# Experts' products of a decoder: tokens as stationary operand, weights as rounded high and low parts made on chip

## What was changed

Inner columns now move and tokens are stationary. The experts are cut into eight groups of four (384 inner columns); gate and up of a group are six fp32r matmuls each (two halves of the contraction by three passes) of 384 columns, with tokens on the outputs' partitions. The routing weight is then a value for each partition and expert, and VectorE multiplies by it, broadcast; the spreading matrix, its transfer and its products are gone. The hidden values are transposed in three 128x128 blocks, split into a high part (ScalarE) and a low part (VectorE), and multiplied by the split down weights in nine fp32r matmuls of 256 columns. The 24 weight chunks of 128x768 are each split on chip: ScalarE copies the high part, GpSimd subtracts for most low parts, and VectorE does so for six. Eight chunks are split ahead of the stage, in places given below, and the other sixteen inside it, into homes of chunks already used. Each group has a transfer of its own, the first three issued between ring chunks.

```diff
@@ -170,9 +141,10 @@
 class Splits:
-    def __init__(self, nc, stack, sem, ring):
+    def __init__(self, st, sem, ring):
         self.ring = ring
-        self.slots = [stack.enter_context(nc.sbuf_tensor(f"split{s}", [P, 2, SLOT], F32R)) for s in range(SPLITS)]
+        self.slots = [st.rounded[:, 2 * s * SLOT:2 * (s + 1) * SLOT].rearrange("p (m n) -> p m n", m=2)
+                      for s in range(SPLITS)]
...
         fold.scalar_fold_keys(act, 1)
+        for i in range(3):
+            st.expert_weights.scalar(act, i)
         fold.scalar_turn(act, 1)
...
         fold.scalar_project(act, 3)
+        for i in range(3, 8):
+            st.expert_weights.scalar(act, i)
         act.wait_ge(mixed_done, 1)
...
         pool.tensor_tensor(heads(12, 2), heads(12, 2), heads(14, 2), ALU.add).then_inc(vprod_pool, 1)
+        for i in range(3):
+            st.expert_weights.subtract(pool, i)
         n.gpsimd(pool)
...
@@ -1677,6 +1655,9 @@
         n.vector(dve)
     def gpsimd(pool):
+        pool.wait_ge(before.x_ready, before.end)
+        for i in range(3, 8):
+            st.expert_weights.subtract(pool, i)
         n.gpsimd(pool)
     return Programs(tensor, scalar, vector, gpsimd), n
...
+GROUPS = EXPERTS // GROUP
+WIDTH = GROUP * INNER
+TURNS = WIDTH // P
+CHUNK = DC * WIDTH
+EARLY_GROUPS = 3
+EARLY_CHUNKS = 8
+USED = (0, 1, 3, 4, 6, 7, 2, 9, 10, 5, 12, 13, 8, 15, 16, 11)
+SPLIT = (9, 10, 8, 12, 13, 11, 15, 16, 14, 18, 19, 17, 21, 22, 20, 23)
+class ExpertWeights:
+    def __init__(self, st, sem, src, early_free, late_free):
+        self.st, self.src, self.free = st, src, (early_free, late_free)
+        ring = st.ring
+        self.loaded = [(st.xT_loaded, 2 * 16), (st.ctx_loaded, 2 * 16), (st.x_loaded, 3 * 16)]
+        self.last_read = {}
+        for g in range(EARLY_GROUPS, GROUPS):
+            s = (len(ring.chunks) + g - EARLY_GROUPS) % SLOTS
+            self.loaded.append((ring.loaded[s], 16 * (ring.loads[s] + 1)))
+            self.last_read[g] = ring.read[s]
+        self.gate_done, self.up_done, self.down_done = (sem(f"ex_{x}") for x in ("gate_done", "up_done", "down_done"))
+        self.vector_done = sem("ex_w_vector_done")
+        self.home = {i: i for i in range(EARLY_CHUNKS)}
+        for i, last in zip(SPLIT, USED):
+            self.home[i] = self.home[last]
+        order = tuple(range(EARLY_CHUNKS)) + SPLIT
+        by_vector = [i for i in SPLIT if i % 3 == 2]
+        self.hi_count = {i: len(st.splits.chunks) + n + 1 for n, i in enumerate(order)}
+        self.lo_arrival = {i: (st.splits.lo_ready, len(st.splits.chunks) + n + 1)
+                           for n, i in enumerate(i for i in order if i not in by_vector)}
+        self.lo_arrival.update({i: (self.vector_done, n + 1) for n, i in enumerate(by_vector)})
+    def group(self, g):
+        area, at = (self.st.area_b, g) if g < EARLY_GROUPS else (self.st.area_a, g - EARLY_GROUPS)
+        return area.whole[:, 3 * CHUNK * at:3 * CHUNK * (at + 1)]
+    def fetch(self, sp, g):
+        sp.wait_ge(*self.free[g >= EARLY_GROUPS])
+        if g in self.last_read:
+            sp.wait_ge(*self.last_read[g])
+        sp.dma_start(self.group(g), self.src[g]).then_inc(self.loaded[g][0], 16)
+    def raw(self, i):
+        return self.group(i // 3)[:, i % 3 * CHUNK:(i % 3 + 1) * CHUNK]
+    def part(self, i, m):
+        at = (2 * self.home[i] + m) * CHUNK
+        return self.st.rounded[:, at:at + CHUNK]
+    def parts(self, i, count):
+        return [self.part(i, m).rearrange("p (a n) -> p a n", a=count) for m in range(2)]
+    def scalar(self, act, i):
+        act.wait_ge(*self.loaded[i // 3])
+        if i == 0:
+            for free in self.st.splits.free:
+                act.wait_ge(*free)
+        if i in SPLIT:
+            last = USED[SPLIT.index(i)]
+            act.wait_ge((self.gate_done, self.up_done, self.down_done)[last % 3], last // 3 + 1)
+        act.activation(self.part(i, 0), self.raw(i), ACT.Copy).then_inc(self.st.splits.hi_ready, 1)
+    def subtract(self, engine, i):
+        engine.wait_ge(self.st.splits.hi_ready, self.hi_count[i])
+        engine.tensor_tensor(self.part(i, 1), self.raw(i), self.part(i, 0),
+                             ALU.subtract).then_inc(self.lo_arrival[i][0], 1)
+    def arrival(self, i):
+        return self.lo_arrival[i]
...
+        pe.wait_ge(st.xs_lo, 1 + TILES + 1)
+        def project(g):
+            for i, bank, done, read in ((3 * g, gate, gate_done, silu_ready), (3 * g + 1, up, up_done, gated_ready)):
+                pe.wait_ge(*weight.arrival(i))
+                if g >= 2:
+                    pe.wait_ge(read, g - 1)
+                w = weight.parts(i, DC)
+                for c, k, m, first, end in passes():
+                    last = pe.matmul(bank[g % 2][:, 0:WIDTH], xs[:, k, c, :], w[m][:, c, :], start=first, stop=end)
+                last.then_inc(done, 1)
+        def turn(g):
+            pe.wait_ge(hidden_ready, g + 1)
+            for j in range(TURNS):
+                last = pe.transpose(turnbank[g % 2][:, tile_cols(j)], flat(hidden[g % 2])[:, tile_cols(j)],
+                                    st.ident[:])
+            last.then_inc(hidden_turned, 1)
         def down(g):
-            pe.wait_ge(hidden_ready, g + 1)
-            for j in range(GROUP):
-                f = GROUP * g + j
-                w = expert_weights(f, 3, DM)
-                last = pe.matmul(out[:, 0:DM], hidden[g % 2][:, j, :], w[:, 2, :], start=f == 0, stop=f == FTILES - 1)
+            i = 3 * g + 2
+            pe.wait_ge(*weight.arrival(i))
+            pe.wait_ge(hiddenT_lo, g + 1)
+            w = weight.parts(i, TURNS)
+            for j in range(TURNS):
+                for k, m in PASSES:
+                    last = pe.matmul(out[:, 0:DM], hiddenT[g % 2][:, k, j, :], w[m][:, j, :],
+                                     start=g == j == k == m == 0, stop=g == GROUPS - 1 and j == TURNS - 1 and k == 1)
             last.then_inc(down_done if g < GROUPS - 1 else n.out_ready, 1)
-        for g in range(GROUPS + 1):
-            if g < GROUPS:
-                if g >= 2:
-                    pe.wait_ge(silu_ready, g - 1)
-                project(g, 0, gate[g % 2], gate_done)
-                if g >= 2:
-                    pe.wait_ge(gated_ready, g - 1)
-                project(g, 1, up[g % 2], up_done)
-                if g == 0:
-                    pe.wait_ge(parts_ready, 1)
-                    pe.matmul(partsbank[0:PARTS * EXPERTS, 0:P], parts[:, :, :].rearrange("p r e -> p (r e)"),
-                              st.identb, start=True, stop=True).then_inc(parts_turned, 1)
-                    pe.wait_ge(partsT_ready, 1)
-                spread_weights(g)
+        project(0)
+        for g in range(GROUPS - 1):
+            project(g + 1)
+            turn(g)
             if g:
                 down(g - 1)
+        turn(GROUPS - 1)
+        down(GROUPS - 2)
+        down(GROUPS - 1)
     def scalar(act):
         before.scalar(act)
+        act.activation(xs[:, 0, :, :], before.turned_columns(0), ACT.Copy).then_inc(st.xs_hi, 1)
         act.wait_ge(less_max, 1)
         act.activation(weights, weights, ACT.Exp).then_inc(exp_ready, 1)
-        for g in range(GROUPS):
+        def silus(g):
             act.wait_ge(gate_done, g + 1)
             if g >= 2:
                 act.wait_ge(gated_ready, g - 1)
-            act.activation(silu[g % 2][:, :, :].rearrange("p j n -> p (j n)"), gate[g % 2][:, :],
-                           ACT.Silu).then_inc(silu_ready, 1)
-            if g == 0:
-                act.wait_ge(parts_turned, 1)
-                act.activation(partsT[:, :], partsbank[0:PARTS * EXPERTS, 0:P], ACT.Copy).then_inc(partsT_ready, 1)
+            act.activation(flat(silu[g % 2]), gate[g % 2][:, 0:WIDTH], ACT.Silu).then_inc(silu_ready, 1)
+        def keep_hidden(g):
+            act.wait_ge(hidden_turned, g + 1)
+            if g >= 2:
+                act.wait_ge(down_done, g - 1)
+            act.activation(hiddenT[g % 2][:, 0, :, :], turned_hidden(g), ACT.Copy).then_inc(hiddenT_hi, 1)
+        first = ((9, 10), (8,), (11,), (16,), (19,), (22,), (), ())
+        second = ((), (12, 13), (15,), (14, 18), (17, 21), (20, 23), (), ())
+        for g in range(GROUPS):
+            silus(g)
+            for i in first[g]:
+                weight.scalar(act, i)
+            if g:
+                keep_hidden(g - 1)
+            for i in second[g]:
+                weight.scalar(act, i)
+        keep_hidden(GROUPS - 1)
...
+        def subtract_hidden(g):
+            dve.wait_ge(hiddenT_hi, g + 1)
+            dve.tensor_tensor(hiddenT[g % 2][:, 1, :, :], turned_hidden(g), hiddenT[g % 2][:, 0, :, :],
+                              ALU.subtract).then_inc(hiddenT_lo, 1)
+        dve.wait_ge(st.xs_hi, 2)
+        dve.tensor_tensor(xs[:, 1, :, :], before.turned_columns(0), xs[:, 0, :, :], ALU.subtract).then_inc(st.xs_lo, 1)
...
         for g in range(GROUPS):
             s = g % 2
```

(105 more changed lines are left out.)

6 lines of the change are left out of this document (removed).

## The computation

```python
logits = x @ gate_w.T                      # 32 experts
masked_w = softmax over the top 8, zeros elsewhere
g = einsum('th,eih->tei', x, w_gate_proj)  # h = 256, i = 96
u = einsum('th,eih->tei', x, w_up_proj)
h = silu(g) * u * masked_w[:, :, None]
out = einsum('tei,ehi->th', h, w_down_proj)
```

## Baseline

| what | value |
|---|---|
| median of 3 runs | 259.0 us (257.64 to 275.53) |
| the profiled execution's own time | 257.67 us |
| its span on the slowest core | 255.7 us (cores 252.4 to 255.7) |
| TensorE matmul busy | 230.7 us, 90% |
| VectorE, ScalarE, GpSimd busy | 145.1, 116.7, 70.8 us |
| GpSimd subtraction for a low part, 128x1024 (L200) | 2380 ns each |
| 10 us stretch 170 to 180: VectorE, ScalarE, GpSimd busy | 9.86, 1.36, 8.29 us |
| the same, 190 to 200 | 5.50, 4.06, 1.93 us |
| TensorE from 222 to 250 | busy 28.00 of 28.00 us, granted clock 1.00 |

### Its profile

The page is one execution under the profiler, slowest core; times in us unless marked ns, Lnnn a source line. Parts: engine busy times, 40 slices in busy tenths (PEclk is TensorE's granted clock), DMA queues, the critical chain, the costliest instruction groups (busy, mean ns, idle before and its releaser), DMA issues.

```text
span 255.7 us, 4218 instructions; the slowest of 8 cores (252.4 to 255.7 us)
## 1 busy us (share of the span) xinstructions
PE 230.7 (90%) x1471; PEld 182.2 (71%) x1474; DVE 145.1 (57%) x418; ACT 116.7 (46%) x397; POOL 70.8 (28%) x51
## 2 busy tenths in 40 slices
PE   5799999999999999899768897899888878999992
PEld 1577999999996658788535554478557655999991
DVE  0177767677657774676545776259794372522322
ACT  2155646546553355888833577340553461410000
POOL 1066655644706533421303000048040000000000
PEclk9589999999999999999999999999999999999998
DMA  5998996762322400490004200228299699300000
GB/s 102 340 290 289 264 293 209 164 202 105 144 86 82 163 1 4 155 368 13 3 0 164 82 3 3 82 82 316 83 309 328 240 353 330 142 3 0 3 0 21
DMA packets 11205, 37.19 MB, mean 145 GB/s; under 512 B 2000, under 2 KB 2896, under 8 KB 11056
## 3 DMA queue, kind: packets, MB, share of 16 engines
q1 hardware_dynamic: 11184, 36.92, 44.7%
HBM read 36.78 MB, written 0.13 MB: 144 GB/s over the span
## 4 chain that ended last, share of the span: by engine, by line
PE 66%; issue 17%; DVE 8%; ACT 5%; DMA 2%; POOL 1%; POOLq 0%; SPq 0%; ACTq 0%; DVEq 0%
PE bank L388 8%; PE banks4to L444 5%; PE bank L732 4%; PE bank L397 3%; PE banks4to L413 3%; PE banks4to L1258 3%; PE banks4to L1401 3%; PE banks4to L433 3%; PE bank L384 2%; PE banks4to L1232 2%; PE banks4to L748 2%; DMA ring<-in_sa_qk 2%; PE banks4to L1417 2%; PE banks4to L422 2%; PE bank L1267 2%
## 5 line engine op out<-in xcount | busy, mean ns | idle before, releaser
L200 POOL TENSOR_TENSOR split<-ring,split 128x1024 fp32r<-128x1024 f32 x18 | 42.8, 2380 | 45.1 <-DVE split L195 45.1
L291 POOL TENSOR_TENSOR rstd<-vareps,minus_half 128x1 f32<-128x1 f32 x8 | 4.6, 578 | 96.6 <-DVE vareps L272 96.6
L388 PE MATMUL bank<-xs,split 128*128 128x256 f32 x168 | 24.9, 297 | 0.0
L388 PEld LDWEIGHTS bank<-xs,split 128*128 128x128 f32 x168 | 22.0, 189 | 0.7
L506 ACT ACTIVATE area_a<-area_a 128x128 f32<-128x128 f32 (+1 forms) x32 | 14.3, 449 | 10.2 <-DVE area_a L543 10.2
L513 ACT ACTIVATE area_a<-banks4to 128x384 f32<-128x384 f32 x16 | 7.9, 491 | 20.2 <-PE banks4to L422 20.0
L1810 DVE TENSOR_TENSOR area_c<-area_c,banks4to 128x512 f32<-128x512 f32 x6 | 4.1, 689 | 20.1 <-PE banks4to L1735 20.1
L444 PEld LDWEIGHTS banks4to<-split,sa_zs 128*128 128x128 f32 x96 | 12.9, 190 | 3.0 <-DVE sa_zs L563 0.9
L444 PE MATMUL banks4to<-split,sa_zs 128*128 128x256 f32 x96 | 14.4, 286 | 0.4 <-DVE sa_zs L563 0.4
L920 POOL TENSOR_TENSOR area_b<-area_b,minus_half 128x4 f32<-128x4 f32 x8 | 8.1, 1010 | 21.6 <-DVE area_b L871 21.5
L1779 ACT ACTIVATE area_c<-bank 128x512 f32<-128x512 f32 x6 | 3.6, 598 | 22.3 <-PE bank L1735 22.2
(11 more groups left out here) (248 smaller groups left out, 557.9 us busy)
## 6 DMA issues: line engine op xcount, KB each, us to landing
area_a<-in_ex_w SPq DMA_DIRECT2D x1, 5376.0 KB, 19.9
ring<-in_fa_wqo SPq DMA_DIRECT2D x8, 512.0 KB, 6.2
area_b<-in_ex_w SPq DMA_DIRECT2D x1, 3840.0 KB, 18.3
ring<-in_sa_qk SPq DMA_DIRECT2D x7, 512.0 KB, 11.0
ring<-in_sa_wv SPq DMA_DIRECT2D x4, 512.0 KB, 10.0
ring<-in_sa_wo SPq DMA_DIRECT2D x4, 512.0 KB, 11.1
ring<-in_ca_wq SPq DMA_DIRECT2D x4, 512.0 KB, 5.4
ring<-in_ca_wo SPq DMA_DIRECT2D x4, 512.0 KB, 3.3
```

The lines of the kernel that those rows point to most:

```text
L200: pool.tensor_tensor(self.slots[s][:, 1, :], self.ring.weights(name, index, SLOT), self.slots[s][:, 0, :], ALU.subtract).then_inc(self.lo_ ...
L388: last = pe.matmul(dst, w[:, k, s, r, c, :], xs[:, m, c, :], start=first, stop=end)
```

## Measured

New time over old: 1.041, so slower.

The changed kernel takes 267.5 us (median of 4 runs, 267.24 to 270.8) against 258.3 us (median of 4, 256.22 to 275.53). The ratio is 1.041, with a 95% interval of 1.029 to 1.054; it is taken of means, 268.3 over 257.6 us. Runs in which the cores of one die were granted a lower clock, as in the one of 275.53 us, are left out of the ratios and of the times from here on, and because this hit every run of the kernel with the small transfers (some cores at about 0.91), that kernel has no time of its own and is read from five cores that were not disturbed.

What follows compares the result with a forecast made beforehand. TensorE was taken to bound the last stage: products of 30.1 us plus about 0.6 and 0.5 made 31.2 us, 3.1 less. With 0.7 us for delays, the gain of 2.4 from some 258 us gave 255.6 us, range 251.5 to 259.5.

Steps and rivals of the forecast that it cites:

- the order of the transfers: Ahead of the experts' stage: a chunk landing late, or ring transfers queued behind the experts' larger ones, delays the chain, 0.7 us.
- The copies on ScalarE that it feared for: Before the experts' stage: three copies of some 0.8 us in 7.20 us idle, five of about 4.1 us in 4.54 us.
- TensorE bounds the last stage, so the number and pitch of its matmuls count there, not the other engines: Experts' stage: TensorE's products run without a gap for 34.3 us, so the matmuls' number and pitch count.
- 3.1 us less in the last stage: Experts' stage: products 30.1 us, plus about 0.6 and 0.5 us of delays, make 31.2 us, 3.1 us less.
- the 30.1 forecast: Experts' products on TensorE: 96 x 0.185 = 17.8, 72 x 0.135 = 9.7 and 24 x 0.11 = 2.6 us.
- GpSimd needs 1.8 us for each chunk and stays ahead: Experts' stage: GpSimd needs about 1.8 us a chunk, 18 us for ten, and stays ahead of TensorE.
- The splits ahead of the stage run on engines with room: Before the experts' stage: the splits' engines have room; ScalarE is idle for 7.20 and 4.54 us.
- The strongest way to the other side: Late transfers hold up differential attention by 3 us, TensorE waits 3 us more for GpSimd's low parts; about 262 us.

Runs made afterwards that it cites:

- the kernel with the small transfers: Changed kernel with the transfers of groups 1 and 2 cut to their first eighth, same place; no time of its own, differential attention ends at 200.8 us (five-core mean).

## Looking back

### Why the prediction was wrong

It said 255.6 us, 2.4 us less than before; the kernel took 267.5 us, about 9 us more. By stages: the experts' was to gain 3.1 us and gained nothing, folded attention stood at nothing and lost 3.6, and differential attention was to lose 0.7 and lost 6.0 in the mean of the cores.

**The main cause is that GpSimd's subtractions for the low parts, counted as free, hold up VectorE.** An operation of VectorE with both operands in SBUF doesn't run beside one of GpSimd; it waits until that instruction ends. With VectorE's subtraction cut from 768 columns to 32 it still took 1.37 us while GpSimd worked, and 0.18 us when it didn't. This costs the change in three places:

- In the experts' stage the multiplication by the routing weights takes 1.64 us instead of 0.56 and VectorE's weight subtraction 2.13 instead of 0.95. A group takes 4.67 us, and the stage 38.1 us as before the change. With GpSimd's ten subtractions there cut to 32 columns, it took 32.9 us, with TensorE at 3.5 us a group and without a gap.
- In folded attention the multiplications by the reciprocals take 1.75 and 1.03 us instead of 0.42, and the stage 17.9 us instead of 14.3. With GpSimd's work of that stretch cut short it took 14.3 us again. About 1.95 us of the 3.6 are the delay itself, as one core that kept its clock at 1.00 over the same gaps took 16.2 us; the rest is TensorE at a clock of 0.50 after the gaps.
- In differential attention two additions of VectorE take 2.17 and 1.91 us instead of 0.69 and 0.42. TensorE's sum waits 2.15 us for them once late transfers don't hide it, and not at all with GpSimd's subtractions cut to 32 columns.

The Trainium skill's page "SBUF — State Buffer", section "Who interferes with whom", states that a VectorE instruction with two SBUF inputs contends with a GpSimd instruction that reads SBUF. It says that only the pair of ports that the two engines share causes contention, and that this pair is an exclusive lock. The durations above agree, as does VectorE's product with one operand in PSUM, at 0.54 us beside GpSimd and without it.

**The second cause is the order of the transfers**, which the prediction named and put at 0.7 us. The copies on ScalarE that it feared for did fit. What came late was a transfer that the kernel had before the change too: the value weights for a product that TensorE runs ahead of the sum of differential attention. They were issued behind two of the experts' transfers of 1,152 KB and took 10.8 us to land (3.2 before the change), until 191.4 us; TensorE stood still for 6.24 us and then ran at half clock. With those two transfers cut to an eighth in the same place, this stage ended at 200.8 us in the mean of the five undisturbed cores instead of 204.4 (198.35 before), and at 201.1 at most instead of 207.4. With them issued behind that chunk at full size, the chunk landed in 4.8 us and the kernel took 263.2 to 265.0 us. The Trainium skill's page "DMA: Bandwidth & Descriptors", section "Queues, rings and completion order", says that on each DMA engine descriptors are consumed in ring order. The chunk's 10.8 us behind the large transfers and 4.8 us ahead of them agree. The order is called second because it takes 3.6 us in the mean of the cores (6.3 on the slowest), where what GpSimd does to VectorE takes 5.3 us in the experts' stage and 3.6 in folded attention.

Point by point:

- "TensorE bounds the last stage, so the number and pitch of its matmuls count there, not the other engines": right of the kernel before, whose products there run with one gap of 0.36 us, and wrong of the changed one. This is the step that failed. TensorE waits for VectorE in five of the eight groups, and VectorE's order of work, 4.67 us a group, sets the pace.
- "3.1 us less in the last stage": nothing was gained, and for TensorE's own work the size was too small. The 384-column matmuls go at a pitch of 1.04/6 = 0.173 us (0.185 was estimated), the 256-column ones at 1.15/9 = 0.128 (0.135) and the transposes at 0.24/3 = 0.08 (0.11). With these the sum of the products is 27.7 us instead of the 30.1 forecast. With GpSimd's ten subtractions there cut to 32 columns the stage fell by 5.3 us.
- "GpSimd needs 1.8 us for each chunk and stays ahead": 1.81 us was the median ahead of the stage and 2.18 inside it, 22.9 us for the ten instead of 18. But its low parts were not what TensorE waited for. The length of GpSimd's work was priced, but not what it does to VectorE.
- "The splits ahead of the stage run on engines with room": right of ScalarE, whose copies ended before the input of differential attention's square came on the slowest core. It was wrong of GpSimd, whose idle time lay beside VectorE's work on the critical path; folded attention was not in the sum at all and lost 3.6 us.
- The strongest way to the other side had late transfers and a wait for GpSimd's low parts, at 262 us. The first happened through another transfer, the value weights that TensorE waited for, and was larger; the second did not happen: TensorE waited for VectorE, not for low parts. The range's top of 259.5 us left both out.

With both costs taken away (two transfers cut to an eighth, seventeen of GpSimd's eighteen subtractions for the experts' weights cut to 32 columns) the kernel took 251.3 and 252.3 us against 257.8 before. That run leaves work out and is no version of the kernel; it shows that the two causes are the whole of the loss but for about 0.5 us, by which differential attention still ended later. In the kernel as timed the two don't add up on the slowest core, where the late chunk covers the 2.15 us.

### What to carry to other kernels

In this kernel GpSimd's idle time was free only where VectorE was idle too or read at least one operand from PSUM. Before work is put on GpSimd, read the timeline of VectorE for the same stretch and count its operations with both operands in SBUF as waiting for a whole instruction of GpSimd; long ones (768 columns here, 1.8 us) hurt most next to short critical ones.

A large prefetch goes behind every small transfer that a product on the critical engine awaits. The order of issue on the queue is to be read against the order of the products, those of the next stage that are woven into this one included. Turning the order was not free here: the copies that then waited for the large transfers made ScalarE some 0.4 us late.

### What the runs showed of the hardware that was not expected

- GpSimd and VectorE took turns in a fixed beat: two subtractions of GpSimd and two SBUF-only operations of VectorE to a group, four turns running between 4.65 and 4.69 us. GpSimd was slowed as well, 2.18 us against 1.81.
- The same waits had different clocks behind them. With the two transfers issued behind the awaited chunk, TensorE waited 1.98 and 1.51 us in folded attention on core 2 and 1.99 and 1.51 on core 1; the granted clock stayed at 1.00 on the first, and the stage took 16.2 us, while it fell to 0.50 (the lower of the two levels, 1.2 GHz) on the second, and the stage took 19.1. After the gap of 6.24 us the eight-matmul product took 3.68 us against 1.89.
- The DMA engines at 99% (read on the slowest core) did not slow VectorE: with GpSimd's subtractions cut short, folded attention took 14.29 us on all eight cores.
